# Adapter as matrices per batch, and probabilities times values per batch without a block diagonal

## The chip, the cores and the metric

One Trainium2 chip, eight cores of two dies, one program on each. Every core takes 16 of the 128 batches and exchanges nothing with the others. The time is the device time of the slowest core, in microseconds (us), as a median of runs. A core has five engines with a queue each: TensorE (PE, its weight loads are shown as PEld), VectorE (DVE), ScalarE (ACT), GpSimd (POOL) and SyncE (SP), which issues the loads. They wait for one another by semaphores only.

## The reference, cut to what matters

Everything is float32. The change lies in the first two parts; the rest (a second modulation, a mixture of eight experts, a second attention with a linear solve, a second mixture) follows from `x`.

```python
# x: 128 batches x 32 steps x 128, conditions: 128 x 64
def _L0_cond_ref(hidden_states, conditions, down_project, down_gamma, down_beta, up_project, up_gamma, up_beta):
    dg = conditions @ down_gamma          # per batch, 32
    db = conditions @ down_beta
    ug = conditions @ up_gamma            # per batch, 128
    ub = conditions @ up_beta
    w_down = down_project[None, :, :] * dg[:, None, :] + db[:, None, :]
    down = jnp.einsum('bsd,bdh->bsh', hidden_states, w_down)
    act = jax.nn.relu(down)
    w_up = up_project[None, :, :] * ug[:, None, :] + ub[:, None, :]
    up = jnp.einsum('bsh,bhd->bsd', act, w_up)
    return up + hidden_states

def _L0_attn_ref(x, ln_gamma, ln_beta, w_qkv, w_out, b_out):
    # layer norm, q k v for 16 heads of 64, rotation of q and k, softmax over the 32 steps of a batch
    probs = jax.nn.softmax(scores, axis=-1)
    out = jnp.einsum('bhij,bhjd->bhid', probs, v)
    return out @ w_out + b_out

x = x + _L0_attn_ref(_L0_cond_ref(x, ...), ...)
```

## The kernel before, in words

A core's 16 batches of 32 steps are 512 tokens: four tiles of 128 tokens, each with four batches. The adapter works on two tiles at a time (`ta`), the attention on one (`tb`, `t`, `td`).

The order of the attention phase is written out by hand: every engine runs the same loop `turn` over t = −2 ... 4. In a turn, the adapter works on half t + 2, the projections, rotation and transposition of q and k on tile t + 1 (`Bq`), scores and softmax on tile t (`Cs`), weighted sum and output projection on tile t − 1 (`Do`). Each engine executes its own list in order, so an instruction that waits holds up everything behind it on its engine. Calls of `mixing(t, ...)` put work of the later parts in between: from turn 1 on the setup of the second modulation, from turn 3 on the first experts. Behind turn 4 the later parts follow alone.

The names that matter here:

- Loads: SyncE issues `start_rows`, `start`, `w_qkv`, `tables`, `w_out`, then all other weights, and last the four tiles of `x` (L212), of which the third and fourth wait for a buffer.
- Gates: three small matmuls (L220, L222) give the gates of all batches as columns, and ScalarE copies them (L352, L353).
- Adapter of a half: `down` (L273) multiplies the tokens with the unmodulated weights and with ones, VectorE multiplies by the gates (`gate_hidden`, L474), `fold` (L282) adds both, ScalarE takes the relu (L368), `up` (L308), VectorE multiplies by the gates (L544) and adds x (L549), and four matmuls against the identity (L339, L340) turn the sum into rows of tokens. Statistics (L483, L488), GpSimd's power (L421, L424), normalization (L496), transposition (L254) and ScalarE's scale and bias (L358) follow. For the first half all that happens in turn −2, for the second, statistics and normalization are in turn 0.
- Projections: `projected` (L230), two matmuls of 512 columns. VectorE rotates by a product with cosines (L452), two with sines (L458) and its part of the addition (L468); GpSimd adds the other part (L416 for q, L429 for k). TensorE transposes q (L303) and k (L327), ScalarE copies them (L384, L390).
- Softmax: scores (L266), maximum and subtraction (L528, L531), exponential (L373), sum and reciprocal (L557, L560). GpSimd adds the output bias to x (`xb`, L434), for which it waits for the load of x, and multiplies exponentials by reciprocals (L437).
- Weighted sum: four transpositions of VectorE (L511), one per batch, each put on the diagonal of a 128x128 block per head (`pbd`, zeroed once), then 16 matmuls, one per head (L295). ScalarE copies the result (L381), eight matmuls project it (`y`, L318), VectorE adds `xb` (L566).
- The router's input of the first half is made by L952, L1719, L1002, L1719.

## Time and profile before

| what | value |
|---|---|
| median of three runs | 325.13 us (325.01 to 325.30) |
| profiled execution | 325.76 us |
| span of its slowest core (first to last instruction) | 323.8 us |
| spans of the eight cores | 320.4 to 323.8 us |
| busy on that core: TensorE, VectorE, ScalarE, GpSimd | 82%, 61%, 39%, 17% |
| mean granted TensorE clock, slowest core and median of a die | 0.914, 0.937 |

The profile shows one execution on the slowest core. A row of the timeline gives the start, the duration, engine, line, operation, the tiles written and read, the shape, how many instructions are merged in it, and in brackets how long the engine had been idle ahead of it and what ended that. A float32 matmul is two records (two passes) on TensorE and two weight loads. A duration of a merged row runs from the start of the first to the end of the last. The tiles `start`, `w_qkv` and most others of the attention phase lie in one buffer that the trace calls `shared`.

### The profile page before, as it was taken

Reading aid. Unit: us, or ns where it says so; the run is one execution under the profiler, and the core shown is the slowest. Engines: PE = TensorE matmul, PEld = TensorE weight load, DVE = VectorE, ACT = ScalarE, POOL = GpSimd, SP = SyncE. Lnnn points to the kernel's source line nnn. Section 1 sums busy time; section 2 is a strip of 40 time slices with the busy share of each in tenths; the row PEclk is TensorE's granted clock in tenths of the full one; section 3 lists DMA queues with packets and bytes.
Section 4 is the critical chain, followed back from the end, with each engine's and each line's share of the span. In section 5 each row is a group of like instructions: output and inputs, shape, how many; then the busy total and the mean of one; then the engine's idle time right before and its main releaser. Section 6 shows DMA issues by size and latency. Waiting matters only on the chain.

```text
span 323.8 us, 5575 instructions; the slowest of 8 cores (320.4 to 323.8 us)
## 1 busy us (share of the span) xinstructions
PE 264.8 (82%) x1711; PEld 211.9 (65%) x1711; DVE 198.0 (61%) x428; ACT 125.8 (39%) x268; POOL 55.3 (17%) x70
## 2 busy tenths in 40 slices
PE   1659779898899999989999471978997699788994
PEld 1324546756688878789689362952995477667894
DVE  0117779796783527682890499768875998443431
ACT  1001433345754647723484212033333335034753
POOL 4012432314021140010501000020000003012123
PEclk9999989799999999999999776765799589799999
DMA  7998950000000002100000000000000000000000
GB/s 180 287 341 254 230 185 10 8 2 4 3 0 2 0 0 45 20 2 0 2 1 1 0 2 0 0 0 3 0 0 0 3 0 2 2 0 0 18 1 16
DMA packets 7672, 13.15 MB, mean 41 GB/s; under 512 B 4071, under 2 KB 6413, under 8 KB 6877
## 3 DMA queue, kind: packets, MB, share of 16 engines
q1 hardware_dynamic: 7645, 12.82, 13.8%
q8 instruction: 14, 0.23, 0.3%
q14 instruction: 13, 0.11, 0.1%
HBM read 12.31 MB, written 0.51 MB: 40 GB/s over the span
## 4 chain that ended last, share of the span: by engine, by line
PE 46%; DVE 18%; issue 11%; SPq 9%; ACT 7%; DMA 5%; POOL 1%; DVEq 1%; ACTq 0%; POOLq 0%
PE ps L1109 9%; SPq L2475 7%; PE ps L929 5%; PE ps L1047 5%; DMA shared<-x 5%; PE ps L913 5%; PE ps L914 4%; PE ps L1038 3%; PE ps L1123 3%; PE ps L947 3%; DVE shared L511 2%; ACT shared L1300 2%; PE ps L318 2%; ACT L1300 2%; DVE p_hid L1652 1%
## 5 line engine op out<-in xcount | busy, mean ns | idle before, releaser
L1652 DVE TENSOR_TENSOR p_hid<-p_sil,ps 128x256 f32<-128x256 f32 x68 | 27.6, 416 | 23.1 <-ACT p_sil L1300 23.1
L1300 ACT ACTIVATE p_sil<-ps 128x256 f32<-128x256 f32 x68 | 25.5, 385 | 32.3 <-PE ps L914 29.0
L1109 PE MATMUL ps<-shared,w_w 128*128 128x128 f32 x128 | 28.7, 396 | 0.7 <-ACT w_w L1300 0.7
L1109 PEld LDWEIGHTS ps<-shared,w_w 128*128 128x128 f32 x128 | 26.2, 219 | 3.6 <-issue 2.3
L230 PE MATMUL ps<-shared 128*128 128x512 f32 x48 | 25.6, 666 | 1.0 <-ACT shared L358 0.8
L929 PEld LDWEIGHTS ps<-w_w,p_hid 128*128 128x128 f32 x144 | 20.8, 191 | 6.1 <-issue 4.7
L1047 PE MATMUL ps<-w_ident,shared 128*128 128x128 f32 x128 | 17.6, 307 | 8.8 <-DVE shared L1835 8.8
L929 PE MATMUL ps<-w_w,p_hid 128*128 128x128 f32 x144 | 22.1, 278 | 2.4 <-DVE p_hid L1652 2.3
L1047 PEld LDWEIGHTS ps<-w_ident,shared 128*128 128x128 f32 x128 | 17.2, 222 | 9.2 <-issue 9.2
L1300 ACT ACTIVATE p_scaled<-ps,p_cw 128x128 f32<-128x128 f32 x68 | 21.0, 369 | 5.2 <-DVE p_cw L2096 2.9
L1300 ACT ACTIVATE shared<-ps 128x256 f32<-128x256 f32 (+4 forms) x28 | 12.4, 479 | 25.8 <-PE ps L947 9.4
L929 PEld LDWEIGHTS ps<-w_w_dn,p_hid 128*128 128x128 f32 x128 | 18.4, 192 | 5.7 <-issue 4.5
L913 PE MATMUL ps<-p_yT,w_w 128*128 128x256 f32 x72 | 22.0, 387 | 0.0
L914 PE MATMUL ps<-p_yT,w_w 128*128 128x256 f32 x72 | 21.4, 379 | 0.0
L929 PE MATMUL ps<-w_w_dn,p_hid 128*128 128x128 f32 x128 | 19.6, 280 | 1.9 <-DVE p_hid L1652 1.6
L913 PE MATMUL ps<-p_xnT,w_w_up 128*128 128x256 f32 x64 | 20.9, 411 | 0.0
L1584 POOL TENSOR_TENSOR p_res<-p_res,p_scaled 128x256 f32<-128x256 f32 x16 | 11.7, 730 | 51.8 <-ACT p_scaled L1300 51.6
L914 PE MATMUL ps<-p_xnT,w_w_up 128*128 128x256 f32 x64 | 20.4, 403 | 0.0
L1300 ACT ACT_TABLE_LOAD x13 | 16.7, 1283 | 5.4 <-DVE shared L1818 2.7
L1584 POOL TENSOR_TENSOR p_acc<-p_acc,p_scaled 128x256 f32<-128x256 f32 x16 | 12.0, 753 | 38.9 <-ACT p_scaled L1300 38.6
L230 PEld LDWEIGHTS ps<-shared 128*128 128x128 f32 x48 | 9.2, 210 | 10.7 <-issue 10.4
L914 PEld LDWEIGHTS ps<-p_yT,w_w 128*128 128x128 f32 x72 | 13.7, 190 | 1.8
(234 smaller groups left out, 487.2 us busy)
## 6 DMA issues: line engine op xcount, KB each, us to landing
w_w<-w SPq DMA_DIRECT2D x1, 2304.0 KB
w_w_up<-w_up SPq DMA_DIRECT2D x1, 2048.0 KB
shared<-w_qkv SPq DMA_DIRECT2D x1, 1536.0 KB, 9.2
late<-early_rows SPq DMA_DIRECT2D x1, 1183.0 KB, 13.5
w_w<-w SPq DMA_DIRECT2D x1, 1152.0 KB
w_w_dn<-w_dn SPq DMA_DIRECT2D x1, 1024.0 KB
shared<-w_out SPq DMA_DIRECT2D x1, 512.0 KB, 11.8
shared<-start SPq DMA_DIRECT2D x1, 353.0 KB, 3.2
```

The lines of the kernel that those rows point to most:

```text
L230: last = nc.tensor.matmul(bank[:, j * 512:(j + 1) * 512], xnT[:, tile, :], w_qkv[:, part * INNER + j * 512:part * INNER + (j + 1) * 512], ...
L913: nc.tensor.matmul(bank[:, 0:CH], wa, x_in, start=True, stop=True)
L914: nc.tensor.matmul(bank[:, CH:2 * CH], wb, x_in, start=True, stop=True).then_inc(up, 1)
L929: last = nc.tensor.matmul(tile_(DOWN_BANKS[u // 2 % 2], n), tile_(hid[:, u % RING, :], n), weights, start=(which == 0 and n == 0), stop=(w ...
L947: last = nc.tensor.matmul(tile_(bank, n), tile_(lhsT, n), rhs, start=True, stop=True)
L1038: last = nc.tensor.matmul(bank, ident[:], prod[:, at:at + size], start=(d == 0), stop=(d == D1 - 1))
L1047: last = nc.tensor.matmul(tile_(M_BANK[0], n), prod[:, (n * H1 + o) * D:(n * H1 + o + 1) * D], ident[:], start=(o == 0), stop=(o == H1 - 1))
L1109: last = nc.tensor.matmul(state[:, h, :], blocks[:, n, first + h].rearrange("p b n -> p (b n)"), U_[:, n, :, first + h], start=True, stop= ...
L1300: return nc.scalar.activation(out_, in_, func, **kw)
L1584: tt(total, before, scaled[:, at % 2, :], ALU.add).then_inc(acc, 1)
L1652: tt(hid[:, u % RING, :], sil[:, u % RING, :], UP_BANK[u % RING][:, CH:2 * CH], ALU.mult).then_inc(mul, 1)
L2475: sp.dma_start(tile[:], dram[name]).then_inc(loaded, 16)
```

## The change

The adapter's weights are now built per batch. TensorE multiplies a batch's condition, broadcast to 128 columns, with the gate weights, which gives the gate row on all partitions; VectorE multiplies the shared weights with it and adds the second gate (`modulated`). A tile's four batches lie side by side as 4 x 32 columns: one matmul of 128 columns gives every token's hidden values under all four batches' weights, and one operation of VectorE takes the relu and masks what belongs to other batches (`own_hidden`). The up matmul adds to the identity times x in the same bank, so the tokens come out as rows with x in them. The fold, ScalarE's relu, the two operations on the up result and the four identity matmuls behind them are gone. The second half of the gates is made in turn −2, ahead of the first transposition; the gates use the banks of the first projections. Statistics and normalization of the second half move from turn 0 to turn −1.

The output adds x by a matmul against the identity ahead of the output projection, so the rows of x are no longer loaded and GpSimd no longer makes `xb`. `start` comes in two loads and holds the weights per tile; ScalarE runs one exponential on a constant at the very start.

The four transpositions of a tile become one over all 128 partitions, which transposes each 32x32 block in place. The weighted sum is 64 matmuls per tile, one per head and batch, of 32 rows, 64 weight columns and 32 moving columns. They go in eight groups of eight; from the third on, each group waits for the group two ahead of it, since two groups of different rows may not write one bank at the same time.

```diff
+        def gates(k):
+            for b in range(k * AB, (k + 1) * AB):
+                last = nc.tensor.matmul(down_gates[:, b, :, :].rearrange("p g a -> p (g a)"), condT[:, b:b + 1].broadcast_to([C, P]),
+                                        w_dgb, start=True, stop=True)
+            last.then_inc(s_pe("down"), 1)
+            pe.wait_ge(*s_act.done("rows"))
+            for t in range(2 * k, 2 * k + 2):
+                last = nc.tensor.matmul(up_gates[:, t, :, :].rearrange("p g d -> p (g d)"),
+                                        cond_rows[:, t * P:(t + 1) * P], w_ugb,
+                                        start=True, stop=True)
+            last.then_inc(s_pe("up"), 1)
...
+        def raised(ta):
+            wait_if(pe, a_dve, "xn", ta - 1)
+            for i in range(2):
+                nc.tensor.matmul(psS[:, i * P:(i + 1) * P], tile_x(2 * ta + i), ident, start=(i == 0), stop=False,
+                                 skip_group_check=True)
+            pe.wait_ge(*s_dve.done("up", ta))
+            pe.wait_ge(*a_dve.done("act", ta))
+            for i in range(2):
+                last = nc.tensor.matmul(psS[:, i * P:(i + 1) * P], act[:, i, :], up_of[:, 2 * ta + i, :], start=False, stop=True,
+                                        skip_group_check=True)
+            last.then_inc(a_pe("up"), 1)
...
             if tile == 0:
+                pe.wait_ge(zeroed, ZEROED)
                 pe.wait_ge(loaded_w, LOADS_W)
+                pe.wait_ge(*s_dve.done("up", 1))
...
+        def weighted(tile):
+            for k in range(2 * GB):
+                if k > 1:
+                    pe.wait_ge(*w_pe.done(f"w{k - 2}", tile))
+                b, bank = (k + 1) // 2 % GB, k % 2
+                rows = slice(b * N, (b + 1) * N)
+                for h in range(bank * HEADS // 2, (bank + 1) * HEADS // 2):
+                    last = nc.tensor.matmul(psZ[h % 2 * HD:(h % 2 + 1) * HD, h // 2 * P + b * N:h // 2 * P + (b + 1) * N],
+                                            v[rows, tile % 2, h * HD:(h + 1) * HD], prT[rows, h, :], start=True, stop=True)
+                last.then_inc(w_pe(f"w{k}"), 1)
...
-                for h in range(HEADS):
-                    last = nc.tensor.matmul(psZ[h % 2 * HD:(h % 2 + 1) * HD, h // 2 * P:(h // 2 + 1) * P],
-                                            v[:, (u + 1) % 2, h * HD:(h + 1) * HD], pbd[:, h, :], start=True, stop=True)
-                last.then_inc(d_pe("pv"), 1)
+                weighted(td)
...
+                nc.tensor.matmul(psS[:, 0:P], tile_x(td), ident, start=True, stop=False)
                 pe.wait_ge(*d_act.done("oT", td))
...
-                pool.wait_ge(x_read[u], (k + 1) * 16)
-                wait_if(pool, d_dve, "x1", t - 2)
-                nc.gpsimd.tensor_tensor(xb[:, u, :], x_in[:, u, :], b_out[:], ALU.add).then_inc(e_pool("xb"), 1)
...
-                for b in range(GB):
-                    rows = slice(b * N, (b + 1) * N)
-                    last = nc.vector.transpose(pbd[rows, :, rows], pr[rows, :, :])
-                last.then_inc(d_dve("probsT"), 1)
+                nc.vector.transpose(prT[:], pr[:]).then_inc(d_dve("probsT"), 1)
...
-            if t == 0:
+            if t == -1:
                 statistics(1)
```

TensorE's list up to the first query projection (L230 before, L259 after), before:

```order
1 L220 MATMUL ps<-shared 64x16
2 L222 MATMUL ps<-shared 128x16 x2
3 L273 MATMUL ps<-shared 64x256
4 L282 MATMUL ps<-shared 32x256
5 L308 MATMUL ps<-shared 128x256 x2
6 L339 MATMUL ps<-shared 128x128
7 L340 MATMUL ps<-shared 128x128
8 L339 MATMUL ps<-shared 128x128
9 L340 MATMUL ps<-shared 128x128
10 L254 MATMUL ps<-shared 128x128 x2
11 L230 MATMUL ps<-shared 128x512 x2
```

and after, with the waits (L219 and L224 are the gates, L234 lowered, L243 and L248 raised, L297 the transposition):

```order
1 L219 MATMUL ps<-shared 128x64 [waits p1_loaded_rows]
2 L219 MATMUL ps<-shared 128x64 x7
3 L224 MATMUL ps<-shared 128x256 [waits p1_gates_act]
4 L224 MATMUL ps<-shared 128x256
...
9 L248 MATMUL ps<-shared 128x128 [waits p1_gates_dve,p1_adapter_dve]
10 L248 MATMUL ps<-shared 128x128
11 L219 MATMUL ps<-shared 128x64 x8
12 L224 MATMUL ps<-shared 128x256 [waits p1_gates_act]
13 L224 MATMUL ps<-shared 128x256
14 L297 MATMUL ps<-shared 128x128 [waits p1_adapter_dve]
15 L297 MATMUL ps<-shared 128x128
16 L259 MATMUL ps<-shared 128x512 [waits p1_zeroed,p1_loaded_w,p1_gates_dve,p1_adapter_act]
```

The second half of the gates now stands ahead of the first transposition, and the first projection waits for VectorE's gates too.

VectorE's list from the queries of tile 0 to the maximum of the scores, before (L452 cosine, L458 sine, L468 addition, L483 and L488 statistics):

```order
7 L452 TENSOR_TENSOR shared<-ps,shared 128x1024
8 L474 TENSOR_TENSOR shared<-ps,p_dgb 64x256
9 L458 TENSOR_TENSOR shared<-ps,shared 128x16x32 x2
10 L468 TENSOR_TENSOR shared<-shared 128x640
11 L452 TENSOR_TENSOR shared<-ps,shared 128x1024
...
18 L468 TENSOR_TENSOR shared<-shared 128x640
19 L483 BN_STATS p_stats<-ps 128x6 x2
20 L488 BN_AGGR p_mv<-p_stats 128x2 x2
21 L528 TENSOR_REDUCE p_mx<-ps 128x16
```

and after (L476 cosine, L482 sine, L528 and L533 statistics, L541 normalization):

```order
22 L492 TENSOR_TENSOR shared<-shared 128x640 [waits p1_rope_dve]
23 L528 BN_STATS p_stats<-ps 128x6 [waits p1_adapter_pe]
24 L528 BN_STATS p_stats<-ps 128x6
25 L533 BN_AGGR p_mv<-p_stats 128x2 [waits p1_adapter_dve,p1_adapter_pool]
26 L533 BN_AGGR p_mv<-p_stats 128x2
27 L476 TENSOR_TENSOR shared<-ps,shared 128x1024 [waits p1_qk_pe]
28 L541 TENSOR_SCALAR shared<-ps,p_mv,p_rstd 128x128 [waits p1_adapter_pool,p1_adapter_pe]
29 L541 TENSOR_SCALAR shared<-ps,p_mv,p_rstd 128x128
30 L482 TENSOR_TENSOR shared<-ps,shared 128x16x32 x2
```

The statistics of the second half stand ahead of the first keys' cosine product, the normalization ahead of their sine products, which GpSimd's part of the rotation waits for.

## Rows read from the trace of the kernel before

**Rows 1.** The head of the page.
```profile
span 323.8 us, 5575 instructions; the slowest of 8 cores (320.4 to 323.8 us)
```

**Rows 2.** Timeline, 0 to 40 us: start, duration, engine, line, operation, tiles.
```profile
1.06 0.57 SPq L200 DMA_DIRECT2D shared<-start_rows  x1
...
3.22 0.43 SPq L200 DMA_DIRECT2D shared<-w_out  x1
...
5.46 0.92 PEld L222 LDWEIGHTS ps<-shared 64*128 64x128 f32 x4
...
6.57 1.28 ACT L352 ACT_TABLE_LOAD   x1 [6.57 <-PE ps L222]
...
17.34 0.49 DVE L483 BATCH_NORM_STATS2 p_stats<-ps 128x6 f32<-128x128 f32 x2 [2.30 <-PE ps L340]
...
19.49 0.73 DVE L496 TENSOR_SCALAR shared<-ps,p_mv,p_rstd 128x128 f32<-128x128 f32 x2 [1.30 <-POOL p_rstd L424]
...
21.84 3.75 PE L230 MATMUL ps<-shared 128*128 128x512 f32 x4 [0.81 <-ACT shared L358]
...
25.70 1.23 DVE L452 TENSOR_TENSOR shared<-ps,shared 128x1024 f32<-128x1024 f32 x1 [5.48 <-PE ps L230]
```

**Rows 3.** Loads: tile, count, size, us from issue to landing.
```profile
shared<-w_out SPq DMA_DIRECT2D x1, 512.0 KB, 11.8
...
shared<-start_rows SPq DMA_DIRECT2D x1, 156.0 KB, 3.0
```

**Rows 4.** Timeline, 37.5 to 72 us.
```profile
44.24 1.65 POOL L429 TENSOR_TENSOR shared<-shared 128x384 f32<-128x384 f32 x1 [3.81 <-DVE shared L458]
...
46.14 1.92 PE L327 MATMUL ps<-shared 128*128 128x128 f32 x8 [2.35 <-POOL shared L429]
...
47.31 0.46 POOL L434 TENSOR_TENSOR shared<-shared 128x128 f32<-128x128 f32 x1 [1.42 <-DMA shared<-x]
...
48.88 2.85 DVE L511 STREAM_TRANSPOSE shared<-shared 32x512 f32<-32x512 f32 x4 [2.35 <-POOL shared L437]
...
50.54 1.10 PE L266 MATMUL ps<-shared 128*32 128x64 f32 x64
...
51.57 1.99 PE L230 MATMUL ps<-shared 128*128 128x512 f32 x4
51.76 1.22 DVE L452 TENSOR_TENSOR shared<-ps,shared 128x1024 f32<-128x1024 f32 x1
...
59.52 3.46 PE L318 MATMUL ps<-shared 128*128 128x128 f32 x16 [1.58 <-ACT shared L381]
```

**Rows 5.** Stretches: length, busy by engine, granted clock, DMA share, GB/s.
```profile
22.00:23.00 1.00, 1.00 (x2) 0.48 (x3) 0.00 (x0) 0.00 (x0) 0.00 (x0) 1.00 0.90 323
...
46.00:47.00 1.00, 0.86 (x5) 0.89 (x6) 0.53 (x3) 0.00 (x0) 0.00 (x0) 0.59 0.05 16
...
98.00:104.00 6.00, 6.00 (x58) 5.52 (x58) 1.37 (x4) 2.62 (x6) 1.25 (x2) 1.00 0.01 3
```

**Rows 6.** Timeline, 68 to 112 us.
```profile
75.81 2.02 PE L318 MATMUL ps<-shared 128*128 128x128 f32 x16 [0.71 <-ACT shared L381]
...
78.22 1.07 PE L327 MATMUL ps<-shared 128*128 128x128 f32 x8 [0.38 <-POOL shared L429]
...
81.76 0.42 DVE L1719 TENSOR_TENSOR p_yT<-ps,p_demod 128x256 f32<-128x256 f32 x1 [1.73 <-PE ps L1002]
...
86.41 1.97 PE L295 MATMUL ps<-shared 128*64 128x128 f32 x32 [0.80 <-DVE shared L511]
...
97.89 1.97 PE L295 MATMUL ps<-shared 128*64 128x128 f32 x32 [0.70 <-DVE shared L511]
```

**Rows 7.** Groups by line and shape, 0 to 84 us: busy, mean ns of one.
```profile
L266 PE MATMUL ps<-shared 128*32 128x64 f32 x256 | 4.4, 219 | 1.5 <-ACT shared L390 1.4
...
L978 PEld LDWEIGHTS ps<-p_demod_k,w_to_tokens 16*128 16x128 f32 x8 | 1.0, 186 | 1.1 <-issue 1.1
...
L969 PEld LDWEIGHTS ps<-p_ssq,p_wsq 128*128 128x128 f32 x6 | 0.7, 192 | 0.0
```

More of the change, by code:

```diff
@@ L151, in sem @@
         return ctx.enter_context(nc.semaphore("p1_" + name))
-    loaded = sem("loaded")
+    loaded_rows, loaded_x, loaded = sem("loaded_rows"), sem("loaded_x"), sem("loaded")
     loaded_w = sem("loaded_w")
-    LOADS, LOADS_W = 2 * 16, 3 * 16
+    LOADS, LOADS_W = 16, 3 * 16
     zeroed = sem("zeroed")
-    ZEROED = 4
-    s_pe = Steps(sem("setup_pe"), "gates")
-    s_act = Steps(sem("setup_act"), "dgb ugb")
-    a_pe = Steps(sem("adapter_pe"), "down fold up sum xnT")
-    a_dve = Steps(sem("adapter_dve"), "gated ups hres stats mv xn")
-    a_act = Steps(sem("adapter_act"), "act xnT")
-    x_read = [sem("x_read_even"), sem("x_read_odd")]
-    e_pool = Steps(sem("bias_pool"), "xb")
+    ZEROED = 3
+    owned = sem("owned")
+    OWNED = 1 + GB
+    s_pe = Steps(sem("gates_pe"), "down up")
+    s_act = Steps(sem("gates_act"), "rows")
+    s_dve = Steps(sem("gates_dve"), "dm down um up")
+    a_pe = Steps(sem("adapter_pe"), "down up xnT")
+    a_dve = Steps(sem("adapter_dve"), "act stats mv xn")
+    a_act = Steps(sem("adapter_act"), "xnT")
     a_pool = Steps(sem("adapter_pool"), "veps rstd")
@@ L175, in attention_phase @@
     d_dve = Steps(sem("out_dve"), "probsT x1")
-    d_pe = Steps(sem("out_pe"), "pv y")
+    d_pe = Steps(sem("out_pe"), "y")
+    w_pe = Steps(sem("weighted_pe"), " ".join(f"w{k}" for k in range(2 * GB)))
     d_act = Steps(sem("out_act"), "oT")
@@ L270, in turn @@
             if A:
-                wait_if(pe, a_act, "xnT", ta - 1)
-                nc.tensor.matmul(psA[0:2 * AH, 0:AT], w_down[:], xT[:, ta * AT:(ta + 1) * AT], start=True,
-                                 stop=True).then_inc(a_pe("down"), 1)
+                lowered(ta)
+                if ta == 0:
+                    pe.wait_ge(loaded, LOADS)
             if Bq:
@@ L279, in turn @@
             if A:
-                pe.wait_ge(*a_dve.done("gated", ta))
-                nc.tensor.matmul(psA[0:AH, AT:2 * AT], fold[:], gated[:], start=True, stop=True).then_inc(a_pe("fold"), 1)
+                raised(ta)
+            if t == -2:
+                gates(1)
             mixing(t, "v")
@@ L333, in turn @@
                     values(tb)
-            if A:
-                pe.wait_ge(*a_dve.done("hres", ta))
-                for i in range(2):
-                    tokens = slice(i * P, (i + 1) * P)
-                    nc.tensor.matmul(psA[:, tokens], hres[:, tokens], ident, start=True, stop=False)
-                    last = nc.tensor.matmul(psA[:, tokens], ups[:, 1, tokens], ident, start=False, stop=True)
-                last.then_inc(a_pe("sum"), 1)
             if t == -2:
@@ L349, in scalar @@
     def scalar(sc_, mixing):
[L351 to L353 removed]
+        sc_.wait_ge(zeroed, 1)
+        nc.scalar.activation(early[:], half[:], ACT.Exp)
+        sc_.wait_ge(loaded_rows, LOADS)
+        nc.scalar.activation(cond_rows[:].rearrange("c (b a) -> c b a", b=B), condT.unsqueeze(2).broadcast_to([C, B, AH]),
+                             ACT.Copy).then_inc(s_act("rows"), 1)
         def normalized(ta):
@@ L444, in vector @@
     def vector(dve, mixing):
-        dve.wait_ge(*s_act.done("ugb"))
+        nc.vector.memset(own_rows[:], 0.0).then_inc(owned, 1)
+        dve.wait_ge(owned, 1)
+        for b in range(GB):
+            nc.vector.memset(own_rows[b * N:(b + 1) * N, b * N:(b + 1) * N], 1.0).then_inc(owned, 1)
         def rope_cos(t, i, psum):
@@ L479, in statistics @@
         def statistics(ta):
-            dve.wait_ge(*a_pe.done("sum", ta))
+            dve.wait_ge(*a_pe.done("up", ta))
             for i in range(2):
-                last = nc.vector.bn_stats(stats[:, i, :], psA[:, i * P:(i + 1) * P])
+                last = nc.vector.bn_stats(stats[:, i, :], psS[:, i * P:(i + 1) * P])
             last.then_inc(a_dve("stats"), 1)
@@ L552, in turn @@
                 normalized(0)
+                modulated(1)
             mixing(t, "sum")
@@ L2394, in layouts @@
     a["sin"] = np.concatenate([-np.sin(ang), np.sin(ang)], 1)
-    a["fold"] = np.tile(np.eye(AH, dtype=np.float32), (2, 1))
     a["ident"] = np.eye(P, dtype=np.float32)
@@ L2446, in layouts @@
     down, up = a.pop("down"), a.pop("up")
-    a["start"] = np.concatenate([a.pop("xT"), down, np.ones_like(down), a["ident"], a.pop("ln_gb")], 1)
-    up = np.pad(np.concatenate([up, np.ones_like(up)], 1), ((0, C - AH), (0, 0)))
-    a["start_rows"] = np.concatenate([a.pop("dgb"), a.pop("ugb").reshape(C, 2 * D), a["condT"], a.pop("fold"), up], 1)
+    xT = a.pop("xT")
+    a["start"] = np.concatenate([down, a["ident"], xT[:, 0:X_HALF], np.tile(up, (GB, 1)), a.pop("ln_gb"), xT[:, X_HALF:]], 1)
+    a["start_rows"] = np.concatenate([a.pop("dgb"), a.pop("ugb").reshape(C, 2 * D), a["condT"]], 1)
     a["tables"] = np.concatenate([a.pop("cos"), a.pop("sin"), a.pop("b_out")], 1)
```

152 lines of the change are left out of this document (75 added, 77 removed).

## The prediction

> **What bounds the kernel now.** The views in this order. The head of the page [rows 1] gives the span of the slowest core, 323.8 us; the profiled execution took 325.76, so 1.96 lies outside the span, and it is 0.63 above the median of 325.13. I work on that core and take the difference off the median. Next the timeline of the first 26 us [rows 2]: up to the first cosine product (L452 at 25.70) nothing overlaps. Load, gates, down, fold, up, statistics, transposition and first query projection follow one another, each engine waiting for the one before, so a microsecond saved here is saved on the path. The projection itself (two matmuls, four passes) takes 3.75 us, against 1.99 for the same four passes at 51.57 [rows 4]: the granted clock column reads 1.00 there [rows 5], but a 128x512 pass of 0.94 us is the 1.2 GHz level; the clock rose only behind it.
>
> Last the timeline of the turns [rows 4, 6]. A turn has no single owner. From 44 to 52 us TensorE waits for GpSimd's part of the key rotation (2.35 us ahead of L327), and GpSimd then waits for x (L434, ended by the DMA), so the probabilities, the four transpositions (2.85 us) and the next cosine product (51.76) come late. From the next turn to 82 us VectorE and TensorE are both nearly full; TensorE's idle pieces are 1.58 ahead of y0 (L318), 0.71 ahead of y1, 0.38 ahead of a key transposition. From 83 to 120 us TensorE is the owner (6.00 of 6 us busy from 98 to 104) [rows 5]; what it still waits for is the transpositions, 0.80 and 0.70 ahead of the weighted sums (L295) [rows 6]. What follows 120 us is untouched and only moves with it.
>
> **The start: −5.5.** Removed on the path: ScalarE's table load (1.28, now done before any data is there), the two gate copies, fold, the ups and hres operations. Added: the gates as matrices. TensorE now waits for start_rows alone: issued at 1.06, 3.0 to landing with 156 KB [rows 2, 3]; it has 84 KB now, so I start at 4.2. Eight 128x64 gate matmuls are 16 passes, each with a load of 128 weight columns: 0.92/4 = 0.23 at this clock (L222), so 3.7, to 7.9. Two 128x256 gate matmuls: 4 passes at half of 0.94, 1.9, to 9.8. VectorE multiplies and adds meanwhile, 0.42 for 128x256 (L1719) [rows 6]. Then lowered (4 passes, 0.9), the masked relu, the sum (8 passes; the 4 against the identity lie beside VectorE): about 12.7 for the start of the statistics, which stand at 17.34 now. From there to the normalized rows nothing changes, 17.34 to 20.22, 2.9, so 15.6. Two things are new behind that. The second half of the gates (5.6 at 1.2 GHz, 2.8 at 2.4) sits on TensorE ahead of the transposition; the second half of the modulation (four operations, 4 x 0.42 and the waits between, about 2.1) sits on VectorE, and the first query projection waits for it, since it takes over the gates' banks. At the high clock VectorE ends last, 15.6 + 2.1 = 17.7; at the low one TensorE, 12.7 + 5.6 = 18.3, then the 1.6 from normalized rows to projection (20.22 to 21.84): 19.9. The projection takes 2.0 or 3.75. So the cosine product starts at 19.7 or 23.7 instead of 25.70: −6.0 or −2.0. TensorE is now busy from 4.2 on almost without a pause, and the one rise of the clock that the trace has at the start came behind 3.75 us of unbroken matmuls [rows 2]. So I take the high clock by then, and −5.5 for what remains of the low one. The projection also waits for the load of w_out: 3.22 + 11.8 = 15.0 [rows 2, 3], half a microsecond later with one DMA more ahead of it. That is covered by 2 us; were it late, it would cost what it is late.
>
> **The weighted sums: 3.5 instead of 1.97 each.** This is the unknown price. Before: 32 passes in 1.97 us (L295), about 55 ns from pass to pass, on two column halves side by side. Now 64 matmuls of 32 rows by 64 weight columns with 32 moving columns: 128 passes. By the nearest row below, the scores (32 weight columns, 64 moving ones, four column groups: 64 passes in 1.10 us with 0.22 for the last, so 14 ns apart) [rows 4, 7], it is 1.9 us. By the nearest above, the 55 ns that 64 weight columns take today, it is 7.0. I take half of 55, 27 ns: the loads are those of today and set the pace once the stream behind each is a quarter as long, and they run on two column halves at once. Fewer rows make a load no cheaper: 186 ns for 16 rows against 192 for 128 (L978, L969) [rows 7]. That is 3.5, and 1.5 more a tile. TensorE's six waits for its own steps cost nothing by this, since eight other matmuls (0.43) run in between. The Trainium skill's page "TensorE: Matmul & The Clock Gate" puts a floor of about 25 ns under the distance of two matmuls (section "Wait — 56ns, not 53.3ns?"). By it a tile would take an estimated 3.2 us and the whole 318.3; the scores' 14 ns in this trace lie below that floor, so it does not bound small column groups here.
>
> **The turns, to the router's input (81.76): −1.7.** No x loads, no xb on GpSimd (0.46 a turn, L434) [rows 4]; one transposition of 128x512 for four of 32x512. That is 2.85/4 = 0.71 if the time goes by the 512 elements of a partition, as the four equal pieces suggest, and 2.85 if by rows. In the first full turn the probabilities can start when the key rotation ends, at 45.9 (44.24 + 1.65) and not behind xb at 47.8, and the transposition is done at 47.8, a microsecond before it starts now. The cosine product then waits for its queries alone. These end at 50.6, at a granted clock of 0.59 and less [rows 5] behind the idle stretch, or at 49.1 at full clock. That stretch shrinks by about 1 us, since the statistics and normalization of the adapter's second half (0.49 + 0.73 and a little) move a turn forward and delay the first keys by some 0.8, so I take the full clock: −2.6 there, +0.3 for the delayed keys. Back goes 1.0: the scores ran 1.2 ahead of the cosine product (50.54, 51.76), and now VectorE waits for them. The longer weighted sum covers the wait ahead of y0 and 0.8 more, but y0 itself (3.46) takes the 2.02 of y1: −0.7. The second weighted sum adds 1.5 and y1's identity term 0.2, less the waits of 0.71 and 0.38, which no longer end last: +0.6. VectorE's 2.1 from the next transposition get through in small part only, −0.3, as TensorE is full: with TensorE free it would be all of it. Together −2.6 + 0.3 + 1.0 − 0.7 + 0.6 − 0.3 = −1.7. With the clock low at both places (1.5 each) it is +1.3.
>
> **From 83 to 120: +1.4.** Two weighted sums more, 2 x 1.5, and the identity terms of y2 and y3, 2 x 0.2, on a full TensorE, nothing covers them; less the two waits for the transpositions, 0.80 and 0.70, and half a microsecond of smaller ones.
>
> **Sum:** −5.5 − 1.7 + 1.4 = −5.8. 325.76 becomes 320.0; by the median, **319.3 us**.
>
> **Rivals.**
> Passes as quick as the scores': 1.9 a tile, 1.6 less for three tiles and about half of it for the first, −5.5: 313.8. For it: 14 ns is measured, and neighbouring groups use other rows and banks. Against it: two column halves, not four, and loads twice as wide. Chance 0.17.
>
> The clock stays low through the second gates: 3.5 back at the start, 322.8. For it: the gate matmuls fill 64 rows and move 64 columns, and here no rise came before 25 us. Against it: none of the earlier groups was unbroken. Chance 0.18.
>
> Slower than before: the small passes cost today's 55 ns, because each waits for its own weights. A tile takes 7.0 then, 3.5 above my price, in full for three tiles and mostly for the first: +13, 332. It decides from 5.8/3.8 = 1.5 us more a tile: 5.0 us, 39 ns a pass. For it: today's passes have exactly that distance with these weight columns. Against it: there the stream of 128 columns explains it as well. Chance 0.10 for anything past that point.
>
> No change that can be measured: the start is shorter, but given back at a load that ends last, or at passes near the 39 ns. Against the load: w_out is there by 15.5, and DMA traffic has ended at 46 us [rows 5]. Chance 0.05.
>
> **How the numbers follow.** Forecast 0.50, quick passes 0.17, low clock 0.18, no change 0.05, slower 0.10. The range runs from 314.0, the quick passes, to 324.3, the low clock with passes of 30 ns; it leaves out the slow case and the edges of the others. A difference under 0.2% can't be told from no change here. Faster 0.85 (the first three), same 0.05, slower 0.10.
>
> **What would show it.** The first cosine product between 19.7 and 20.5 us; 64 matmuls of a weighted sum in 3.5 us; GpSimd never waiting for a DMA; one transposition of 0.7 us; the third query projection and y0 at 2.0 each; the router's input 7 us earlier, and the part behind 120 us unchanged in length. A weighted sum over 5 us, or the first projection still at 3.75, would make the prediction wrong.

## The result and the profile after

The changed kernel takes **332.0 us** (median of four runs, 331.8 to 333.8) where the kernel before took 325.2 beside it: a ratio of 1.0222 [1.0185, 1.0258] (the brackets hold the 95% interval), slower. Forecast was 319.3 with a range from 314.0 to 324.3. All ratios compare executions in which neither die ran slowed down against the other; of the block diagonal and of the repeated start below that leaves two each.

The head of the page of the changed kernel (the profiled execution took 331.79 us), against [rows 1], and its row of the chain of waits by line, in which L283 is the weighted sum:

```profile
span 330.2 us, 6420 instructions; the slowest of 8 cores (325.0 to 330.2 us)
...
PE ps L1142 9%; PE ps L962 6%; PE ps L259 6%; PE ps L946 6%; PE ps L947 5%; PE ps L1080 5%; PE ps L283 4%; PE ps L1071 3%; PE ps L354 3%; PE ps L1156 2%; PE ps L219 2%; ACT shared L1333 2%; PE ps L363 1%; PE ps L980 1%; DVE p_hid L1685 1%
```

**The start.** Timeline of the same core (7), 0 to 26 us, TensorE and the first cosine product; it answers to [rows 2]. L219 and L224 are the gate matmuls, L259 the projection, L476 the cosine product.

```profile
3.48 3.64 PE L219 MATMUL ps<-shared 64*128 64x64 f32 x16 [3.48 <-DMA shared<-start_rows]
6.92 2.02 PE L224 MATMUL ps<-shared 64*128 64x256 f32 x4
...
11.96 3.67 PE L219 MATMUL ps<-shared 64*128 64x64 f32 x16
15.43 2.02 PE L224 MATMUL ps<-shared 64*128 64x256 f32 x4
...
18.88 3.75 PE L259 MATMUL ps<-shared 128*128 128x512 f32 x4 [0.81 <-ACT shared L388]
...
22.73 1.23 DVE L476 TENSOR_TENSOR shared<-ps,shared 128x1024 f32<-128x1024 f32 x1 [4.22 <-PE ps L259]
```

The second gates take as long as the first, and the projection 3.75 us: from 3.48 to 22 us TensorE hardly pauses, and yet all of it runs at 1.2 GHz. The cosine product comes 3.0 us earlier than at 25.70, not 6. Four of the eight cores are like this one. On the other four the clock rises behind the matmuls on 128 rows that stand between the gates (8.87 to 12.04 on core 0), and is lost again behind the second gates; core 0:

```profile
11.97 2.29 PE L219 MATMUL ps<-shared 64*128 64x64 f32 x16
14.09 1.08 PE L224 MATMUL ps<-shared 64*128 64x256 f32 x4
...
16.98 3.75 PE L259 MATMUL ps<-shared 128*128 128x512 f32 x4 [1.41 <-DVE shared L511]
```

Their cosine product starts at 20.8 to 21.1, the others' at 22.7 to 22.9. All eight cores run the same matmuls at nearly the same times; why four of them rise is not shown.

**The turns.** The same core, 46 to 94 us, against [rows 4, 6]. L555 is the transposition, L344 the transposition of q on TensorE, L354 the output projection.

```profile
46.42 1.89 PE L259 MATMUL ps<-shared 128*128 128x512 f32 x4
46.71 0.71 DVE L555 STREAM_TRANSPOSE shared<-shared 128x512 f32<-128x512 f32 x1
48.48 1.23 DVE L476 TENSOR_TENSOR shared<-ps,shared 128x1024 f32<-128x1024 f32 x1 [1.06 <-PE ps L259]
...
52.67 3.94 PE L283 MATMUL ps<-shared 32*64 32x32 f32 x128
56.55 1.97 PE L344 MATMUL ps<-shared 128*128 128x128 f32 x8
...
60.02 3.62 PE L354 MATMUL ps<-shared 128*128 128x128 f32 x16
...
73.43 4.14 PE L283 MATMUL ps<-shared 32*64 32x32 f32 x128
77.50 1.97 PE L344 MATMUL ps<-shared 128*128 128x128 f32 x8
...
79.69 3.21 PE L354 MATMUL ps<-shared 128*128 128x128 f32 x16
...
86.29 0.42 DVE L1752 TENSOR_TENSOR p_yT<-ps,p_demod 128x256 f32<-128x256 f32 x1 [1.76 <-PE ps L1035]
...
90.07 3.39 PE L283 MATMUL ps<-shared 32*64 32x32 f32 x128
```

The third sum takes 3.39 us, the first two 3.94 and 4.14, and what follows these two runs at about half speed: q's transposition 1.97 us, the output projection 3.62 and 3.21 instead of 2.02. The router's input stands at 86.29, 4.5 us later than before instead of 7 earlier.

Core 1 of the same execution had no such stretch behind its first sum. Its timeline there:

```profile
52.74 3.35 PE L283 MATMUL ps<-shared 32*64 32x32 f32 x128
56.02 1.09 PE L344 MATMUL ps<-shared 128*128 128x128 f32 x8
...
57.84 1.95 PE L354 MATMUL ps<-shared 128*128 128x128 f32 x16
```

The view by stretches shows the clock (columns: length, busy time of PE, PEld, DVE, ACT and POOL, granted clock, DMA share, GB/s), first core 7, where the clock falls at 55.0, then core 1, then core 2:

```profile
52.00:55.00 3.00, 3.00 (x101) 2.97 (x102) 1.87 (x6) 0.00 (x0) 0.76 (x1) 1.00 0.00 0
55.00:65.00 10.00, 10.00 (x80) 9.94 (x77) 5.15 (x12) 2.69 (x3) 2.70 (x2) 0.50 0.01 2
...
53.00:63.00 10.00, 10.00 (x172) 8.63 (x169) 8.26 (x22) 4.72 (x5) 2.70 (x2) 1.00 0.01 2
71.00:81.00 10.00, 10.00 (x91) 8.97 (x88) 2.39 (x5) 3.69 (x4) 2.69 (x2) 0.67 0.00 2
...
53.00:63.00 10.00, 10.00 (x86) 9.94 (x82) 4.97 (x11) 2.68 (x3) 2.69 (x2) 0.50 0.01 2
71.00:81.00 10.00, 10.00 (x162) 9.82 (x161) 3.42 (x7) 3.17 (x4) 2.69 (x2) 0.66 0.01 2
```

By the profile TensorE is busy all the time, in the 3 us ahead of the fall too. Cores 2 and 7 have the granted clock at 0.50, the 1.2 GHz level, for a whole stretch. A low stretch begins during or behind the first sum on six of eight cores, the second on all eight, the third on none, the fourth on all, there for 3.4 us. What spares the third sum, made of the same matmuls, no run shows.

The stages, as lengths between markers of the timelines (the first, fourth and fifth cosine product, x1 of tiles 0 and 1, the first matmul of the generated weights L1021, the end of the span):

| stage | before, core 3 | after, core 7 | after, core 1 | 128 rows (below), core 7 |
|---|---|---|---|---|
| to the first cosine product | 25.70 | 22.73 | 22.89 | 22.52 |
| to the fourth | 15.93 | 18.26 | 18.18 | 18.00 |
| to the fifth | 10.13 | 7.49 | 7.49 | 7.49 |
| to x1 of tile 0 | 11.39 | 15.27 | 11.34 | 12.05 |
| to x1 of tile 1 | 14.89 | 19.26 | 18.52 | 16.22 |
| to the generated weights | 42.27 | 44.90 | 44.89 | 44.26 |
| to the end | 203.5 | 202.3 | 202.2 | 204.9 |

Core 7 against core 3: 3.0 and 2.6 won, 2.3, 3.9, 4.4 and 2.6 lost by the generated weights, +7.6; 1.2 less behind them.

### The profile page after: what moved, and what is told of

Read it like the earlier page. It is cut to its first block, busy times and chain, and to the rows that moved or that the text cites. A ratio compares the mean times of both kernels' runs of the same rounds, so it can differ in the third digit from the quotient of the medians.

```text
span 330.2 us, 6420 instructions; the slowest of 8 cores (325.0 to 330.2 us)
## 1 busy us (share of the span) xinstructions
PE 275.9 (84%) x2129; PEld 229.5 (70%) x2129; DVE 193.1 (58%) x425; ACT 125.4 (38%) x266; POOL 51.9 (16%) x65
## 4 chain that ended last, share of the span: by engine, by line
PE 64%; DVE 14%; issue 10%; ACT 7%; POOL 1%; DVEq 1%; DMA 1%; ACTq 0%; POOLq 0%
PE ps L1142 9%; PE ps L962 6%; PE ps L259 6%; PE ps L946 6%; PE ps L947 5%; PE ps L1080 5%; PE ps L283 4%; PE ps L1071 3%; PE ps L354 3%; PE ps L1156 2%; PE ps L219 2%; ACT shared L1333 2%; PE ps L363 1%; PE ps L980 1%; DVE p_hid L1685 1%
## 5 line engine op out<-in xcount | busy, mean ns | idle before, releaser
L259 PE MATMUL ps<-shared 128*128 128x512 f32 x48 | 26.9, 695 | 2.1 <-ACT shared L409 1.3
L962 PEld LDWEIGHTS ps<-w_w,p_hid 128*128 128x128 f32 x144 | 21.7, 198 | 6.0 <-issue 4.3
L962 PE MATMUL ps<-w_w,p_hid 128*128 128x128 f32 x144 | 22.7, 283 | 2.3 <-DVE p_hid L1685 2.3
L1080 PE MATMUL ps<-w_ident,shared 128*128 128x128 f32 x128 | 16.2, 292 | 8.8 <-DVE shared L1868 8.8
L946 PE MATMUL ps<-p_yT,w_w 128*128 128x256 f32 x72 | 22.4, 394 | 0.0
L1080 PEld LDWEIGHTS ps<-w_ident,shared 128*128 128x128 f32 x128 | 15.9, 207 | 9.2 <-issue 9.2
L947 PE MATMUL ps<-p_yT,w_w 128*128 128x256 f32 x72 | 22.1, 390 | 0.0
L946 PE MATMUL ps<-p_xnT,w_w_up 128*128 128x256 f32 x64 | 20.5, 403 | 0.0
L947 PE MATMUL ps<-p_xnT,w_w_up 128*128 128x256 f32 x64 | 19.8, 393 | 0.0
L259 PEld LDWEIGHTS ps<-shared 128*128 128x128 f32 x48 | 9.9, 226 | 11.6 <-issue 11.3
```

The lines of the kernel that those rows point to most:

```text
L259: last = nc.tensor.matmul(bank[:, j * 512:(j + 1) * 512], xnT[:, tile, :], w_qkv[:, part * INNER + j * 512:part * INNER + (j + 1) * 512], ...
L946: nc.tensor.matmul(bank[:, 0:CH], wa, x_in, start=True, stop=True)
L947: nc.tensor.matmul(bank[:, CH:2 * CH], wb, x_in, start=True, stop=True).then_inc(up, 1)
L962: last = nc.tensor.matmul(tile_(DOWN_BANKS[u // 2 % 2], n), tile_(hid[:, u % RING, :], n), weights, start=(which == 0 and n == 0), stop=(w ...
L1080: last = nc.tensor.matmul(tile_(M_BANK[0], n), prod[:, (n * H1 + o) * D:(n * H1 + o + 1) * D], ident[:], start=(o == 0), stop=(o == H1 - 1))
```

## The experiments

The theories: **A**, the 32-row matmuls make the granted clock fall, and what follows pays; **B**, the longer sum alone costs it; **C**, the adapter does; **H**, the short moving streams or the waits between the groups, not the rows (in the run with the keys inside: the sum's matmuls, whatever stands between them). F and G concern the start and are told there. Each ratio is to the kernel before on the same chip. "Low" counts the 16 first and second sums of the eight cores by the trace: where a stretch at the low level begins during the sum or up to 8 us behind its start. The marker is the first generated weight, the median of eight cores.

| kernel | ratio [95%] | one sum, us | low of 16 | marker, us |
|---|---|---|---|---|
| before | 1 | 1.97 | 3 | 119.5 |
| changed | 1.0222 [1.0185, 1.0258] | 3.4 | 14 | 124.4 |
| adapter alone | 0.9941 [0.9912, 0.9970] | 1.97 | 0 | 117.0 |
| sum alone | 1.0348 [1.0312, 1.0383] | 3.35 | 16 | 128.5 |
| 128 rows, block diagonal | 1.0149 [1.0112, 1.0187] | 3.9 | 3 | 123.2 |
| old sum twice | 1.0165 [1.0131, 1.0198] | 3.7 | 0 | 121.2 |
| dense matmuls between | 342.8 and 346.3 us | 12.4 to 14.3 (first) | 16 | 136.2 |
| keys inside | 1.0398 [1.0370, 1.0426] | 7.2 to 8.5 (with keys) | 16 | 131.5 |
| half the heads | 0.9988 [0.9973, 1.0002] | 2.3 | 11 | 117.3 |
| 128 rows alone | 1.0084 [1.0058, 1.0110] | 3.9 | 1 | 119.9 |
| 128 rows, no waits | 332.1 us, once | 3.9 | 4 | 122.3 |
| old sum on 32 rows | 1.0055 [1.0031, 1.0080] | 1.97 | 11 | 121.3 |
| gates on 128 rows | 0.9918 [0.9879, 0.9958] | 1.97 | 0 | 114.7 |
| filler ahead | 1.0001 [0.9970, 1.0032] | 1.97 | 0 | 118.4 |
| both at the start | 0.9873 [0.9827, 0.9918] | 1.97 | 0 | 113.8 |
| the same again | 0.9896 [0.9829, 0.9962] | 1.97 | 0 | 114.8 |
| changed, start mended | 1.0117 [1.0081, 1.0153] | 3.35 | 14 | 123.0 |

### The two halves of the change apart

The first keeps the adapter, the start and the residual, and takes the old sum (the sum-only run is the reverse edit, in the kernel before):

```diff
-                nc.vector.transpose(prT[:], pr[:])
+                for b in range(GB):
+                    last = nc.vector.transpose(pbd[rows, :, rows], pr[rows, :, :])
...
-            for k in range(2 * GB):
...
+            for h in range(HEADS):
+                last = nc.tensor.matmul(..., v[:, tile % 2, h * HD:(h + 1) * HD], pbd[:, h, :], start=True, stop=True)
```

> One part alone: the changed adapter, start and residual, with the weighted sum of before (four transpositions on a block diagonal, 16 matmuls a tile). Theory A (the small matmuls of the weighted sum make the granted clock fall, and what follows on a full TensorE runs at half speed): the low stretches right behind the weighted sums are gone, the start keeps its 3 us and the third query projection its 3, 318 to 322 us. Theory B (only the length of the weighted sum counts, 1.5 us a tile more than before on a full TensorE): 332 - 4 x 1.5, 325 to 327. Theory C (the loss comes from the changed adapter, gates and statistics in another turn): 328 or more.

> The other part alone: the adapter, start and bias of before, with one transposition and 64 small matmuls per weighted sum. Theory A (clock): low stretches behind the weighted sums on every core as in the changed kernel, 330 to 335 us. Theory B (length alone): 325.2 + 4 x 1.5 less some 2 us for the shorter transposition, 328 to 330. Theory C (adapter): 325 or less.

The adapter alone is faster than the kernel before, 2.5 us at the marker, so C falls. The sum alone costs 9.0 at the marker, more than theory B's four times 1.5; its 337.1 us lie above A's 330 to 335 too. The adapter-only time, 0.994, is 2 us above what A gave. In the profiled execution the part behind the marker took 201.5 to 204.3 us on seven cores and 207.4 on the slowest, whose clock was at 1.2 GHz for 52.6 us there against 32 to 38 on the others.

### Length, rows, streams

```diff
+            for h in list(range(HEADS)) * 2:
```

> The changed adapter with the weighted sum of before, computed twice over into the same place: 32 matmuls of 128 rows and 128 moving columns, 2 x 1.97 = 3.9 us a tile, half a microsecond longer than the 64 small ones. Theory A (clock): no low stretch behind it; at most 4 x 1.97 over the kernel with the single sum, 325 to 328 us, below the changed kernel although its sums are longer. Theory B (length alone): 4 x 0.5 over the changed kernel, 333 to 334.

7.0 us of longer sums cost 4.1 at the marker, 0.59 for each, and no sum has a low stretch behind it. Its sums are longer than the changed kernel's, and it is 3.2 earlier at the marker, though its transpositions are the long ones. Its time, 1.0165 (some 331 us), is above A's 325 to 328. In the profiled execution the slowest core's later part took 207.6, which accounts for some of that; at the end of the kernel this run and the changed one differ by 0.6% only, and their intervals overlap. So B holds for part of the loss, and it is the marker, not the time, that tells the two apart here.

```diff
-   v[rows, tile % 2, h * HD:(h + 1) * HD], prT[rows, h, :]
+   v[:, tile % 2, h * HD:(h + 1) * HD], pbd[:, h, rows]
```

> The changed kernel, but each of the 64 matmuls of a weighted sum uses all 128 rows (the block diagonal is back with its four transpositions, each matmul takes 32 moving columns of it); number, order, waits and moving columns of the matmuls stay. Theory A1 (the clock falls since only 32 of 128 rows work): a sum takes 3.4 us still, no low stretch behind it, 2 us back for the transpositions in part: 323 to 327 us. Theory A2 (the clock falls since the matmuls are short streams, 32 columns, whatever the rows): the low stretches stay, 331 to 335. Theory B (length alone): 331 to 334 with or without low stretches.

14 low stretches became 3, as A1 has it. The time, 331, missed A1's 323 to 327 and stands at the edge of B's 331 to 334: a sum took 3.92, not 3.4, and the long transpositions came back as well, so that the time decides nothing. A cleaner run came later.

```diff
-                for h in range(bank * HEADS // 2, (bank + 1) * HEADS // 2):
+                for h in range(bank * HEADS // 2, bank * HEADS // 2 + HEADS // 4):
```

> The changed kernel with half of the heads left out of the weighted sum (32 of the 64 matmuls per tile; the output then lacks them): about 1.7 us a tile, a little less than the 1.97 of the sum before. Theory A (it is the 32 rows): with a sum of the old length there are still low stretches behind the first and second sum on several cores, where the old sum has none, but fewer than 14 of 16; 322 to 328. Theory B (length alone): no low stretch, and a time at or below that of the changed adapter with the old sum, 0.994 of the kernel before or less, 320 to 323.

With sums of nearly the old length the clock still falls behind the second one on all cores, and behind the first on three. So the clock does not need a sum longer than the old one. A sum takes 2.28, not 1.7: with four matmuls in a group, the starts of two passes lie up to 0.35 us apart after every second group, which looks like TensorE waiting for its own groups.

### Dense work inside the sum

```diff
+                if tile == 0 and k + 2 < 2 * GB:
+                    pe.wait_ge(*w_pe.done(f"w{k}", tile))
+                    for _ in range(2):
+                        last = nc.tensor.matmul(psZ..., ident, w_qkv..., start=True, stop=True)
```

> The changed kernel with dense matmuls (128 rows, 128 columns, two after each of the first six groups, 12 in all, about 2.7 us at 2.4 GHz) put between the groups of the first weighted sum alone; the other three sums stay. Theory A (few rows at work make the clock fall): the low stretch behind the first sum, on 6 of 8 cores of the changed kernel, is gone on most, and the time from the start of that sum to x1(0) is 7.2 + 2.7, about 10, on all cores alike, instead of 7.2 on the cores without a low stretch and 10 to 11 on those with one; the low stretch behind the second sum stays on all cores. Theory B (the low stretches are by chance, or come from TensorE's load as a whole): the first low stretch stays and the time from sum to x1(0) is 12.5 or more on 6 of 8.

```diff
-                projected(psY, tb, 1).then_inc(b_pe("k"), 1)
+                if not Do:
+                    projected(psY, tb, 1).then_inc(b_pe("k"), 1)
...
+                if keys is not None and k in (2, 5):
+                    part = key_half(keys, (k - 2) // 3)
```

> The changed kernel, with the two matmuls of the key projection (128 rows, 512 moving columns, the same work as before) moved from ahead of the first and second weighted sum to between their groups, one behind group 2 and one behind group 5; nothing waits more than before. The experiment with dense matmuls between the groups had made TensorE wait twelve times as well and so changed two things; here no wait is added. Theory A (the stretch of 32-row matmuls makes the clock fall, and dense work within it holds it): low stretches behind the first two sums go from 14 of 16 to few, 326 to 329 us. Theory H (the clock falls by the sum's matmuls whatever stands between): 14 of 16 stay, 331 to 334 us.

Both missed what A forecast: the low stretches stay, 16 of 16, and the second run, 338.4 us, lies above the other theory's 331 to 334 too. Timeline of the first sum of the second run (core 7); L288 is the sum, L258 the keys:

```profile
49.71 1.47 PE L288 MATMUL ps<-shared 32*64 32x32 f32 x48
...
51.11 1.28 PE L258 MATMUL ps<-shared 128*128 128x512 f32 x2
...
52.32 2.38 PE L288 MATMUL ps<-shared 32*64 32x32 f32 x48
...
54.63 2.08 PE L258 MATMUL ps<-shared 128*128 128x512 f32 x2
```

The clock falls at 51.9, 2.2 us into the sum and within the first half of the keys; the two halves take 1.28 and 2.08 us, where such a half takes 1.0 at full clock (two in 1.99), and VectorE waits 3.67 for them. Work on 128 rows in between does not hold the clock, against A as it was put there. That the fall comes early because the keys no longer stand ahead of the sum is a guess. The run with dense matmuls is a poor experiment: with its waits, and most of it at the low clock, the first sum took 12.4 to 14.3 us.

### Rows, and nothing else

> The changed kernel with one thing altered: each of the 64 matmuls of a sum takes all 128 rows of values and of the transposed probabilities instead of the 32 of its batch. The single transposition, the order, the waits and the moving columns stay. This leaves out the separation of the batches: the output sums over the four batches of a tile. Theory A (the rows at work decide): low stretches behind the first and second sum go from 14 of 16 to 4 or fewer; a sum takes 3.9 instead of 3.4 us, some 0.5 x 4 x 0.6 = 1.2 us back; 328 to 330. Theory H (the short stream of 32 columns decides, or the waits between groups): 14 of 16 stay, 333 to 335.

> The changed adapter with the old weighted sum, but each of its 16 matmuls takes the first 32 rows alone, of values and of the block diagonal; 128 moving columns, no waits between, 1.97 us a sum as before. This leaves out three of the four batches of a tile. Theory A (the rows at work decide): low stretches behind the first and second sum on several cores (the 128-row form had none on 8 cores), 3 us or more above the 128-row form, 326 or more. Theory H (the short stream decides) and B (the length decides): none, 322 to 324.

> As the run on 128 rows with one transposition, and without the waits between the groups of a sum, which 128-row matmuls do not need (the batches of a tile are summed here too). If the waits cost nothing, as the prediction had it, a sum takes the same 3.9 us; if they cost what the half sum suggests (2.28 us for half the matmuls, 0.57 above half of 3.42), 3.4 us.

The new form on 128 rows, against the changed kernel:

```diff
-   v[rows, tile % 2, h * HD:(h + 1) * HD], prT[rows, h, :]
+   v[:, tile % 2, h * HD:(h + 1) * HD], prT[:, h, :]
```

The old form on 32 rows, against the adapter alone:

```diff
-   v[:, tile % 2, h * HD:(h + 1) * HD], pbd[:, h, :]
+   v[0:N, tile % 2, h * HD:(h + 1) * HD], pbd[0:N, h, :]
```

The second sum of core 7, new form on 128 rows:

```profile
68.89 3.93 PE L283 MATMUL ps<-shared 128*64 128x32 f32 x128
72.75 1.09 PE L344 MATMUL ps<-shared 128*128 128x128 f32 x8
...
74.14 2.02 PE L354 MATMUL ps<-shared 128*128 128x128 f32 x16
```

The old form on 32 rows:

```profile
67.81 2.60 PE L278 MATMUL ps<-shared 32*64 32x128 f32 x32
70.35 1.97 PE L339 MATMUL ps<-shared 128*128 128x128 f32 x8
...
72.54 3.51 PE L349 MATMUL ps<-shared 128*128 128x128 f32 x16
```

And the old form on 128 rows (the adapter alone):

```profile
69.10 1.97 PE L278 MATMUL ps<-shared 128*64 128x128 f32 x32
71.00 1.10 PE L339 MATMUL ps<-shared 128*128 128x128 f32 x8
...
72.94 2.02 PE L349 MATMUL ps<-shared 128*128 128x128 f32 x16 [0.62 <-ACT shared L401]
```

More rows in the new form take the low stretches from 14 to 1 and the marker from 124.4 to 119.9, although each sum is half a microsecond longer. Fewer rows in the old form take them from 0 to 11 and the marker from 117.0 to 121.3, at the same length, same stream, no waits between. That is A against H, both ways, and the times agree: 1.0084 against 1.0222, and 1.0055 against 0.9941. Rows are not the only cause of a low stretch: the three runs of the new form on 128 rows have 3, 1 and 4 of 16, and the kernel before has 3, and these were not traced. Without the waits a sum on 128 rows takes 3.93 as with them, so groups of eight hide them.

### The start

```diff
-   condT[:, b:b + 1].broadcast_to([C, P]), w_dgb
+   all_rows[:, 2 * AH + 2 * D + b:...].broadcast_to([P, P]), w_dgb     (w_dgb and w_ugb on P rows too)
...
+        nc.vector.memset(all_rows[C:P, :], 0.0).then_inc(padded, 1)
```

> The changed adapter with the old weighted sum, and the gate matmuls on 128 rows instead of 64 (the upper 64 rows hold zeros, set by two small memsets beside the load); number and width stay. Theory A (the clock at the start stayed low because the gate matmuls work on half the rows): the clock rises on all cores before the second gates end, these take some 2.9 us instead of 5.7 at 1.2 GHz, the first cosine product stands at 19 to 21 us on all cores instead of 22.8 on five and 20.9 on three, and the kernel takes 1 to 3 us less than the one it is made from, 321 to 323. Theory F (the rise comes at a time of its own, whatever runs): unchanged, 20.9 to 23.0 us as before, 323 to 325.

```diff
+        for _ in range(5):
+            nc.tensor.matmul(psZ[:, 0:P], filler[:], filler[:], start=True, stop=True)
         pe.wait_ge(loaded_rows, LOADS)
```

> The changed adapter with the old weighted sum, and five matmuls of 128 rows on a constant while TensorE waits for the first load (from about 1.4 to 4 us; they feed nothing). Theory A: dense work ahead of the 64-row gates is lost again while these run, so the first cosine product stays at 20.9 to 23.0 us or gains on some cores alone, and half a microsecond may be added; 323 to 325. Theory G (only the time since TensorE became busy counts): the rise comes 2 us earlier, the cosine product at 20 to 21 on all cores, 322.

> Both of the two above. Theory A: unbroken work on 128 rows from 1.4 us on, so the clock rises before the first gates end on some cores, and before the second gates on all; the first cosine product at 17.5 to 20, 320 to 322. Theory F (a time of its own): 20.9 to 23.5, 323 to 325.

> The changed adapter with the old weighted sum, gate matmuls on 128 rows and the five matmuls on a constant once more, on another chip beside the other three: 0.985 to 0.992 of the kernel before.

The start of core 7 with gates on 128 rows:

```profile
3.50 3.65 PE L221 MATMUL ps<-shared 128*128 128x64 f32 x16 [3.50 <-DMA shared<-start_rows]
...
11.55 2.21 PE L221 MATMUL ps<-shared 128*128 128x64 f32 x16
13.60 1.08 PE L226 MATMUL ps<-shared 128*128 128x256 f32 x4
...
16.74 1.96 PE L262 MATMUL ps<-shared 128*128 128x512 f32 x4 [1.44 <-DVE shared L512]
```

And the projection of core 0:

```profile
16.22 3.51 PE L262 MATMUL ps<-shared 128*128 128x512 f32 x4 [1.44 <-DVE shared L512]
```

The upper 64 rows hold zeros, and the second gates take 2.21 + 1.08 instead of 3.67 + 2.02 (1.90 to 2.21 + 1.08 on all eight cores), the projection 1.96 instead of 3.75. On cores 0, 1, 4 and 6 the clock falls again at 16.0 to 17.3, and the projection takes 2.7 to 3.6. The first cosine product stands at 18.6 to 20.0 on all cores, where the adapter alone has 20.8 to 23.0. F (a rise at a time of its own) falls. The time, some 324, is 1 above A's 321 to 323. The filler alone moves nothing (21.3 to 23.2) and pushes the gates back a little; G (the time since TensorE became busy) falls, and the time, 1.0001, is above what either theory gave. Both together give 17.8 to 19.2 in the first run and 18.4 to 20.0 in the second, so what the filler adds to the padding is not shown. At the end of the kernel the steps are smaller than at the marker, and the intervals of 0.9941 and 0.9918 overlap; both together, 0.9873 and 0.9896, beat the kernel before and the changed one.

> The changed kernel with its sums as they are, and the start mended: gate matmuls on 128 rows, and five matmuls on a constant ahead of them. If the losses of the start and of the sums are separate, the first cosine product stands at 18 to 19 us, some 4 us earlier than in the changed kernel, and all of that arrives at the end: 327 to 329 us. If the changed kernel's loss hangs on when the start ends (the turns waiting for something that does not come earlier), 331 to 332.

1.0117 against 1.0222: the time falls by 1.0%, some 3.4 us, and the 14 low stretches stay, so the two losses stand beside each other. The first cosine product is at 18.5 to 20.0, but the marker gains 1.4 only; the rest lies behind it, in a part that the edit leaves alone (201.0 to 201.7 us against 201.5 to 204.1). That all of the start arrives, as forecast, is not shown.

## Why the prediction was wrong

**The start, −5.5: failed.** The term was "So I take the high clock by then". The rise in [rows 2] came behind a projection on 128 rows; the gates work on 64. On four cores it never rose, on four it fell again behind the second gates, and the projection takes 3.75 on both kinds. That it was high "by then" is the step that failed: −3.0 came of it, not −5.5. The low-clock case of the same paragraph gave 23.7; measured 22.73, since the first load landed at 3.48 instead of 4.2 and the statistics started at 12.14 instead of 12.7. Padding the rows gave the second gates the high clock on all cores, and 18.6 to 20.0, the figure forecast for it being 19.7. The rival that the clock stays low through the second gates was right as far as it went.

**The weighted sum, 3.5 us: right in size,** 3.39 where the clock is whole, 26.5 ns a pass. The reason given, weight loads that set the pace on two column halves, no run tests, so the size may be luck. The groups' waits cost nothing on 128 rows; on 32 rows no run leaves them out. By the floor of about 25 ns in the Trainium skill's page "TensorE: Matmul & The Clock Gate" (section "Wait — 56ns, not 53.3ns?") the estimate was 3.2; the measurement is nearer to it than to the scores' 14 ns.

**The turns to the router's input, −1.7: failed, +7.5** (56.06 us from the first cosine product before, 63.56 after). Right in it: the transposition 0.71, GpSimd without a load, the third query projection 1.89, the fifth cosine product 2.6 closer to the fourth, and the first sum's extra length hidden (from its start to x1 of tile 0 7.2 us on core 1, 7.0 with the old sum in the adapter alone). Wrong are three terms. The "+0.3 for the delayed keys" measured 2.3 to the fourth cosine product: 1.6 at the first keys, which wait behind the statistics and a slow projection, and a low stretch at 38 us on this core; on the three cores without that stretch the fourth comes 17.0 to 17.1 behind the first, +1.1. "y0 itself (3.46) takes the 2.02 of y1" was 3.62; the 3.46 it was read from was a low stretch of the slowest core, and on five of the other cores of the kernel before the stage to x1 of tile 0 took 10.3, not 11.39. And the working allowed the low clock only "at both places (1.5 each)", because I took its cause to be the idle time ahead of them. Here it comes with the sum itself, at 26.5 ns a pass and without idle time, and the low stretch covers what follows it: 3.9 us at the first sum (15.27 against 11.34 on core 1), and some 3 at the second (19.26 against 16.22 on 128 rows).

**From 83 to 120, +1.4: +3.1** (from the router's input to the generated weights 38.55 before, 41.62 after; the table's 2.6 begins at x1 of tile 1). The extra sums came in at 2 x 1.43 and a low stretch stands behind the fourth; of the savings I took off, little is left to see. **The part behind,** unchanged as forecast: 203.5 and 202.3. Together −3.0 + 7.5 + 3.1 − 1.2 = +6.4, where the forecast had −5.8; three quarters of the gap, 9.2, are the turns.

**The rivals.** "Slower than before" had 0.10 and was tied to slow passes, from 39 ns. The result landed on its 332, by another mechanism: passes of 26.5 ns that lower the clock for others. It was not among the rivals, though the low-clock rival named the 64 rows of the gates as its reason; the same question was never put to the 32 rows of the sums. The lower end of the range, 314.0, also left out the quick rival's own 313.8.

What the clock costs in all: from the adapter alone to the changed kernel the marker moves by 7.3. Length accounts for 4 x 1.43 x 0.59 = 3.4, the shorter transposition gives 1.1 back (7.49 against 8.61 from the fourth to the fifth cosine product), which leaves 5.0. From the run on 128 rows: 4.5, and 4 x 0.53 x 0.59 = 1.3 more for its longer sums, 5.8. So an estimated 5 to 6 us, at the price of 0.59 that the old sum twice gave. The low stretch at 35 to 38 us, which the adapter alone shows too on six cores, was not traced to a cause.

## What to carry to other kernels

A matmul is not priced by its own duration alone: where it fills few rows, look at the granted clock behind it, and charge what stands there at half speed. Removing zeros from a product (a block diagonal) cost more here than the zeros did, and adding rows of zeros to the gates paid. Where one number comes from the slowest of eight cores, compare a marker on every core before believing a mechanism.

## What the runs showed of the hardware that was not expected

- The granted clock falls to 1.2 GHz with TensorE busy for 3.00 of 3.00 us ahead of the fall (core 7, 52 to 55 us). The Trainium skill's page "TensorE: Matmul & The Clock Gate" (section "Part 1: The HAM clock gate") has the gate go by how busy TensorE has been lately; the trace before agrees in that the clock fell at 46.2 us, behind 2.35 us of idle TensorE [rows 4, 5], but busy by the profile was not enough here: behind the sums on 32 rows it fell in 14 of 16 places, behind the same passes on 128 rows in 1 of 16, and in 3 and 4 in two kernels like it.
- Rows of zeros count: the padding of the gates (second gates at the high clock on eight cores), and three quarters of the block diagonal (0 low stretches of 16 with them, 11 without).
- From 3.5 to 17 us TensorE worked almost without a pause in the changed kernel, mostly on 64 rows: the clock did not rise on four cores and did not last on the others. With the same passes on 128 rows it was high in the second gates on all eight, and fell again for the projection on four.
- Fewer rows made a short pass a little cheaper: 26.5 ns on 32 rows (3.39 / 128), 30.7 on 128 (3.93 / 128).
